# Sparse attention: head 2 weighted on ScalarE, three heads summed on GpSimd into a double-buffered score, scores up to two tiles ahead

**Profiler page.** One profiled execution on the slowest core, in us unless ns is written; L12 is line 12 of the kernel. 1 busy time (PEld: TensorE's weight loads), 2 busy tenths in 40 slices (PEclk: granted clock), 3 DMA queues, 4 the chain that ended last, 5 costly groups with the idle time before them and its releaser, 6 DMA issues. The chain is left out here.

```text
span 2266.8 us, 27508 instructions
## 1 busy us (share of the span) xinstructions
PE 1566.5 (69%) x6887; PEld 1094.1 (48%) x6887; DVE 1597.9 (70%) x4063; ACT 1106.9 (49%) x1672; POOL 919.6 (41%) x779
## 2 busy tenths in 40 slices
PE   3779963858674897476447788757677888867582
PEld 3357751324421775264234556545555565554451
DVE  5327857476621685676976999999558999976787
ACT  2315643553331564224435778756246777753254
POOL 1555760140055487214615454433135445522064
PEclk9989986979687898677769999988889999988596
DMA  7222316000012231100000000000000000000001
GB/s 272 110 66 81 99 58 242 0 0 0 1 36 71 72 101 59 75 0 1 0 37 1 0 0 0 0 0 0 1 1 1 0 0 0 0 0 1 0 0 37
DMA packets 36395, 80.67 MB, mean 36 GB/s; under 512 B 13280, under 2 KB 17376, under 8 KB 35680
## 3 DMA queue, kind: packets, MB, share of 16 engines
q1 hardware_dynamic: 25952, 56.61, 7.1%
q0 software_dynamic: 9216, 19.02, 2.6%
q10 hardware_dynamic: 1152, 4.19, 0.5%
HBM read 39.64 MB, written 40.14 MB: 35 GB/s over the span
## 5 line engine op out<-in xcount | busy, mean ns | idle before, releaser
L2606 PE MATMUL ea_p_s<-e_ikt,ea_iqs 128*128 128x512 f32 x1024 | 283.3, 419 | 53.9 <-ACT ea_relu L2681 46.4
L2681 ACT ACTIVATE ea_relu<-ea_p_s 128x1024 f32<-128x1024 f32 x256 | 250.9, 1028 | 92.0 <-PE ea_p_s L2606 85.0
L2552 POOL TENSOR_TENSOR ea_relu<-ea_relu,e_tiebreak 128x1024 f32<-128x1024 f32 x64 | 150.6, 2374 | 253.9 <-ACT ea_relu L2687 253.9
L2606 PEld LDWEIGHTS ea_p_s<-e_ikt,ea_iqs 128*128 128x128 f32 x1024 | 183.6, 191 | 137.4 <-ACT ea_relu L2681 79.5
L2767 DVE MAX8 ea_cand<-ea_score 128x8 f32<-128x64 f32 x1024 | 181.0, 263 | 7.7 <-DVE ea_score L2760 7.7
L2559 POOL TENSOR_TENSOR ea_relu<-ea_relu 128x1024 f32<-128x1024 f32 x64 | 150.4, 2371 | 0.3 <-ACT ea_relu L2687 0.3
L2612 PE MATMUL ea_p_l<-e_kt,ea_qs 128*128 128x512 f32 x256 | 123.2, 605 | 38.3 <-DVE g_x L2830 38.3
L2687 ACT ACTIVATE ea_relu<-ea_relu,ea_first_weights 128x1024 f32<-128x1024 f32 x128 | 140.1, 1151 | 0.4 <-POOL ea_first_weights L2542 0.4
L2626 PE MATMUL ea_p_l<-ea_probt,e_v 128*128 128x128 f32 x1024 | 126.6, 284 | 7.1 <-ACT ea_probt L2698 7.1
L2620 PE MATMUL ea_p_l<-g_ident,ea_prob 128*128 128x128 f32 x512 | 72.6, 303 | 85.1 <-ACT ea_prob L2691 85.1
L2626 PEld LDWEIGHTS ea_p_l<-ea_probt,e_v 128*128 128x128 f32 x1024 | 121.2, 197 | 17.2 <-ACT ea_probt L2698 16.9
(11 more groups left out here) (724 smaller groups left out, 4375.3 us busy)
## 6 DMA issues: line engine op xcount, KB each, us to landing
x_slots<-early_zeros SPq DMA_DIRECT2D x16, 650.0 KB, 6.9
y_rows<-early_zeros SPq DMA_DIRECT2D x16, 512.0 KB, 7.9
ae_rows<-x_slots SPq DMA_DIRECT2D x8, 650.0 KB, 5.3
ce_rows<-x_slots SPq DMA_DIRECT2D x8, 650.0 KB, 5.6
ae_weights<-w_top SPq DMA_DIRECT2D x16, 256.0 KB, 2.9
ce_weights<-w_top SPq DMA_DIRECT2D x16, 256.0 KB, 2.8
af_w1t<-w1t_top SPq DMA_DIRECT2D x1, 2048.0 KB, 8.6
af_w<-w_top SPq DMA_DIRECT2D x1, 2048.0 KB, 13.8
```

The costliest lines, as they stand in the source:

```text
L2552: nc.gpsimd.tensor_tensor(part, part, tiebreak[:, half * HALF:(half + 1) * HALF], ALU.add).then_inc(pooled.sem, 1)
L2606: last = nc.tensor.matmul(p_s[:, k % 2, c * GROUP:(c + 1) * GROUP], iqs[:, h, :], ikt[:, part, at:at + GROUP], start=(part == 0), stop=(pa ...
L2681: nc.scalar.activation(relu[:, k, :], p_s[:, k % 2, :], ACT.Relu).then_inc(rectified.sem, 1)
```

**Old kernel.**

| | us |
|---|---|
| time, median of 3 runs | 2263.63 (2257.76 to 2264.13) |
| the profiled execution | 2268.6, its span 2266.8 |
| VectorE (DVE) busy | 1597.9 |
| TensorE (PE) busy | 1566.5 |
| ScalarE (ACT) busy | 1106.9 |
| GpSimd (POOL) busy | 919.6 |
| attention loops of the two sequences | about 1232 to 1620 and 1670 to 2035 in the span |

**Reference program.**

```python
head_scores = jax.nn.relu(jnp.einsum('bqhd,bkd->bhqk', iq, ik))
index_scores = jnp.einsum('bhqk,bqh->bqk', head_scores, iw)
_, top_idx = jax.lax.top_k(index_scores, 32)
mask = mask.at[batch, row, top_idx].set(True)
attn_bias = jnp.where(mask, 0.0, -jnp.inf)
logits = jnp.einsum('bqd,bkd->bqk', Q, K) * scale + attn_bias
attn = jax.nn.softmax(logits, axis=-1)
attn_out = jnp.einsum('bqk,bkd->bqd', attn, V)
return attn_out @ w_o.T + b_o
```

**Patch.** ScalarE now scales heads 0, 1 and 2, and GpSimd adds the tie-break and all three into `score`, which has two buffers for alternate tiles. VectorE adds head 3 alone, and finishes the rows of the tile before after it has written the mask. TensorE computes units 0 to 3 of tile n+2 at the end of tile n's turn, units 4 and 5 of n+1 ahead of the transposes and 6 and 7 behind the product with the values, and the projection moves ahead of logits chunk 1. ScalarE's order follows, and its loop body holds four tiles; VectorE's and GpSimd's loop bodies hold two.

```diff
-        score = s.sb("score", [P, SEQ])
+        score = s.sb("score", [P, 2, SEQ])
...
+            def sum_heads(n, par, h):
+
                 for half in range(HALVES):
-                    part = relu[:, half, :]
-                    pool.wait_ge(weighed.sem, weighed.ready(FIRST * n + half))
-                    nc.gpsimd.tensor_tensor(part, part, tiebreak[:, half * HALF:(half + 1) * HALF], ALU.add).then_inc(pooled.sem, 1)
-
-            def add_second_head(n):
-                for half in range(HALVES):
-                    part = relu[:, half, :]
-                    pool.wait_ge(pooled.sem, pooled.ready(FIRST * n + half))
-                    pool.wait_ge(weighed.sem, weighed.ready(FIRST * n + 2 + half))
-                    nc.gpsimd.tensor_tensor(part, part, relu[:, 2 + half, :], ALU.add).then_inc(pooled.sem, 1)
-
-            def ahead_of(n, at_last=False):
-
-                pool.wait_ge(scored.sem, scored.ready(UNITS * n + UNITS - 1))
-                last_pair(n + 1)
-                pool.wait_ge(logits.sem, logits.free(n))
+                    part = score[:, par, side(half)]
+                    pool.wait_ge(weighed.sem, weighed.ready(STEPS * n + HALVES * h + half))
+                    if h > 0:
+                        pool.wait_ge(summed.sem, summed.ready(STEPS * n + HALVES * (h - 1) + half))
+                    nc.gpsimd.tensor_tensor(part, relu[:, HALVES * h + half, :], part if h > 0 else tiebreak[:, side(half)], ALU.add)\
+                        .then_inc(summed.sem, 1)
+
+            def body(n, par, ahead=2):
                 take_queries(n)
-                pool.wait_ge(weighed.sem, weighed.ready(FIRST * n + 3))
-                take_weights(n + 1)
-                break_ties(n + 1)
-                if not at_last:
+                if ahead > 1:
                     pool.wait_ge(scored.sem, scored.ready(UNITS * (n + 1) + 3))
                     first_pair(n + 2)
-                add_second_head(n + 1)
+                if ahead > 0:
+                    pool.wait_ge(masked.sem, masked.free(n + 1))
+                    pool.wait_ge(added.sem, added.ready(HALVES * n + 1))
+                    for h in range(EARLY):
+                        sum_heads(n + 1, 1 - par, h)
+                if ahead > 1:
+                    pool.wait_ge(scored.sem, scored.ready(UNITS * (n + 1) + UNITS - 1))
+                    last_pair(n + 2)
+                    pool.wait_ge(weighed.sem, weighed.ready(STEPS * (n + 1) + STEPS - 1))
+                    take_weights(n + 2)
 
...
-            def body(n, behind=True, ahead=True):
-                if ahead:
-                    pe.wait_ge(first_queries.sem, first_queries.ready(n + 1))
-                    score_units(n + 1, range(2))
+            def body(n, behind=True, ahead=2):
+                if ahead > 0:
+                    pe.wait_ge(last_queries.sem, last_queries.ready(n + 1))
+                    score_units(n + 1, (4, 5))
                 if behind:
                     transpose_probs(n - 1)
-                if ahead:
-                    score_units(n + 1, range(2, FIRST))
-                if behind:
                     attend(n - 1)
+                if ahead > 0:
+                    score_units(n + 1, (6, 7))
                 pe.wait_ge(queries.sem, queries.ready(n))
                 take_logits(n, (2, 3)).then_inc(late_logits.sem, 1)
-                take_logits(n, (1,))
                 if behind:
                     project(n - 1)
+                take_logits(n, (1,))
 
                 pe.wait_ge(finished.sem, finished.free(n))
                 take_logits(n, (0,)).then_inc(logits.sem, 1)
-                if ahead:
-                    pe.wait_ge(last_queries.sem, last_queries.ready(n + 1))
-                    score_units(n + 1, range(FIRST, UNITS))
+                if ahead > 1:
+                    pe.wait_ge(first_queries.sem, first_queries.ready(n + 2))
+                    score_units(n + 2, range(4))
 
...
             def rectify(n, units):
                 for k in units:
                     act.wait_ge(scored.sem, scored.ready(UNITS * n + k))
-                    if k < HALVES:
-                        act.wait_ge(added.sem, added.free(FIRST * n + k))
-                    elif k < FIRST:
-                        act.wait_ge(pooled.sem, pooled.free(FIRST * n + k))
+                    if k < STEPS:
+                        act.wait_ge(summed.sem, summed.free(STEPS * n + k))
                     else:
-                        act.wait_ge(added.sem, added.free(FIRST * n + k - FIRST))
+                        act.wait_ge(added.sem, added.free(HALVES * n + k % 2))
                     nc.scalar.activation(relu[:, k, :], p_s[:, k % 2, :], ACT.Relu).then_inc(rectified.sem, 1)
 
             def weigh(n, h):
                 act.wait_ge(weights_in.sem, weights_in.ready(n))
                 for k in range(HALVES * h, HALVES * h + HALVES):
                     act.wait_ge(rectified.sem, rectified.ready(UNITS * n + k))
-                    nc.scalar.activation(relu[:, k, :], relu[:, k, :], ACT.Copy, scale=first_weights[:, h:h + 1]).then_inc(weighed.sem, 1)
+                    nc.scalar.activation(relu[:, k, :], relu[:, k, :], ACT.Copy, scale=early_weights[:, h:h + 1]).then_inc(weighed.sem, 1)
 
...
-            def body(n, behind=True, ahead=True):
-                rectify(n, range(FIRST, UNITS))
+            def body(n, behind=True, ahead=2):
                 if behind:
                     exponentials(n - 1)
-                if ahead:
-                    rectify(n + 1, range(2))
+                if ahead > 0:
+                    weigh(n + 1, 1)
                 if behind:
                     keep_transposed(n - 1)
-                if ahead:
-                    weigh(n + 1, 0)
-                    rectify(n + 1, range(2, FIRST))
+                if ahead > 0:
+                    rectify(n + 1, (4, 5))
+                    weigh(n + 1, 2)
                 if behind:
                     keep_output(n - 1)
-                if ahead:
-                    weigh(n + 1, 1)
-
-            rectify(0, range(2))
+                if ahead > 0:
+                    rectify(n + 1, (6, 7))
+                if ahead > 1:
+                    rectify(n + 2, (0, 1))
+                    weigh(n + 2, 0)
+                    rectify(n + 2, (2, 3))
+
...
             body(0, behind=False)
-            with act.Fori(1, N - 1) as n:
-                body(n)
-            body(N - 1, ahead=False)
+            body(1)
+            with act.Fori(0, (N - 4) // 4) as i:
+                for k in range(4):
+                    body(4 * i + k + 2)
+            body(N - 2, ahead=1)
+            body(N - 1, ahead=0)
...
+            def add_last_head(n, par):
+                for half in range(HALVES):
+                    part = score[:, par, side(half)]
+                    dve.wait_ge(rectified.sem, rectified.ready(UNITS * n + UNITS - HALVES + half))
+                    dve.wait_ge(summed.sem, summed.ready(STEPS * n + STEPS - HALVES + half))
+                    nc.vector.scalar_tensor_tensor(part, relu[:, STEPS + half, :], weight(n, IH - 1), part, ALU.mult, ALU.add)\
+                        .then_inc(added.sem, 1)
+
...
-                for k in range(FIRST, UNITS):
-                    h, half = divmod(k, 2)
-                    part = score[:, half * HALF:(half + 1) * HALF]
-                    step = FIRST * n + k - FIRST
-                    dve.wait_ge(rectified.sem, rectified.ready(UNITS * n + k))
-                    if h == 2:
-                        dve.wait_ge(pooled.sem, pooled.ready(FIRST * n + 2 + half))
-                    else:
-                        dve.wait_ge(added.sem, added.ready(step - 2))
-                    nc.vector.scalar_tensor_tensor(part, relu[:, k, :], weight(n, h), relu[:, half, :] if h == 2 else part,
-                                                   ALU.mult, ALU.add).then_inc(added.sem, 1)
-
-                dve.wait_ge(added.sem, added.ready(FIRST * n + FIRST - 1))
+                add_last_head(n, par)
+                dve.wait_ge(added.sem, added.ready(HALVES * n + 1))
...
-                    if behind and r == 1:
-                        finish_rows(n - 1)
...
-                nc.vector.tensor_scalar(prob[:, :], score[:, :], best[:, 7:8], -MASKED, ALU.is_lt, ALU.mult).then_inc(vdone, 1)
+                nc.vector.tensor_scalar(prob[:, :], score[:, par, :], best[:, 7:8], -MASKED, ALU.is_lt, ALU.mult).then_inc(vdone, 1)
+                if behind:
+                    finish_rows(n - 1)
...
-            select(0, behind=False)
-            with dve.Fori(1, N) as n:
-                select(n)
+            select(0, 0, behind=False)
+            with dve.Fori(0, (N - 2) // 2) as i:
+                select(2 * i + 1, 1)
+                select(2 * i + 2, 0)
+            select(N - 1, 1)
```

More of the change, by code:

```diff
@@ L2476, in attention_select @@
     HALVES = 2
-    FIRST = 4
+    EARLY = 3
+    STEPS = HALVES * EARLY
     SPAN = 64
```

(117 more changed lines are left out.)

**Outcome.** The kernel now needs 1.7% more time.

| | before | after |
|---|---|---|
| time, median | 2260.7 us (4 runs) | 2297.86 us (4 runs) |
| ratio | | 1.0167, 95% interval 1.0151 to 1.0183 |
| the profiled execution, its span | 2268.6, 2266.8 | 2299.09, 2297.3 |
| VectorE busy | 1597.9 | 1551.1 |
| ScalarE busy | 1106.9 | 1151.7 |

The kernel became slower by about 37 us, though VectorE, the busiest engine, lost 47 us of work.

A forecast was written before the change was run, and what follows sets the result against it. It took the ScalarE and TensorE cycle as the bound: 26 steady tiles +36 us, last tiles -6 and starts +2 each half, about 5 us hidden by VectorE's slack, in sum about +22: 2285 us, range 2245 to 2315.

The forecast's parts named there:

- ScalarE and TensorE set the pace: Attention loop, exponential to exponential: this cycle of 21.26 us gets longer, 22.6 to 23.1, ScalarE still idling about 4 us.
- the rival that the added work is the cost: Rival from the follow-up runs: the added work of ScalarE and GpSimd, not the order, is the cost; no chance given.
- A steady tile costs 1.4 us more, 36 us in all: Steady tiles of the attention loop: each costs 1.4 us more, and 26 of them add 36 us.
- 2.0 for scores 6 and 7: Between the product with the values (attend) and the logits: a pair of scores adds 2.0 us to the cycle.
- a stall of 1.1: The stall of 1.14 us until VectorE finishes the rows goes, since another logits chunk covers it.
- 2.1 for the scaling: After the last logits, before the next exponential: a scaling among the relus adds 2.1 us to the cycle.
- the table load: ScalarE's table load of 1.28 us goes; if run once in four tiles, 1.0 us is saved in the first half.
- a short wait: A wait of 0.4 us between ScalarE's relus goes from the cycle.
- The starts cost 2 us each: Start of each half: it waits for three heads on GpSimd, 2 us more each half.
- The last two tiles save 6 us a half: End of each half: the last two tiles run without work ahead, 6 us less each half.
- VectorE's slack hides 5 us of the tile that selects again: The one tile that selects again: VectorE's slack hides about 5 us of it.
- GpSimd stays under the pace with 14 us of sums: GpSimd gets 14 us of sums per tile and stays under VectorE's possible pace of about 18.7 us.

**Why the prediction was right, and where its terms were off.**

The forecast was slower, 2285 us in a range of 2245 to 2315; 2297.86 us was measured, against 2260.7 before. A tile is 128 queries; each of the two sequences, or halves, has 16. A steady tile is one from the middle of a half, and its length is the time from one exponential of ScalarE to the next.

**Main cause.** The change gives VectorE less to do and yet lengthens two other things. The first is the cycle from one exponential to the next through ScalarE and TensorE, which VectorE's work had only just covered. In a steady tile it grew from 21.2 us to 22.2, because the new order puts scores 6 and 7 between the product with the values and the logits, and a scaling among the relus that follow. Scores 6 and 7 (1.93 us) fill a wait of 1.53 us for VectorE that stood there before, so from the product to the scores behind the logits it is 8.8 us instead of 8.7; from these scores to the next exponential, where the scaling of head 0 stands now, it is 7.3 us instead of 6.3. (With scores 6 and 7 put back ahead of the product, the first relu of the tile two ahead came 14.8 us after the exponential instead of 16.5, but ScalarE then waited 3.0 us for its weights behind GpSimd's sums, and the kernel took 2337.1 us.) With head 2 given back to VectorE and the new order kept, the tile still took 22.2 us and the kernel 2286.7 us; with scores 6 and 7 put back ahead of the product as well (and the weights copied early), the tile took 21.3 us and the kernel 2268.4 us, against 2262.6 of the kernel before in that comparison. The second part is the start of each half, 10 to 11 us longer: the first tile waits for three heads on GpSimd, and the first exponential stands behind work for two more tiles. With two heads on GpSimd and the new order the starts were 4.2 and 4.3 us shorter.

TensorE's clock isn't the cause of the longer tile, though its mean granted clock in steady tiles was 0.99 to 1.00 (of 2.4 GHz) before and 0.96 after. A changed tile with a clock of 0.92 and one with 0.99 take 22.21 and 22.23 us; in the first the transposes took 2.75 us instead of 1.97, and TensorE still waited 1.15 us for ScalarE behind them.

**ScalarE and TensorE set the pace (right).** It was read that their cycle was as long as VectorE's 21.15 us and would become longer, 22.6 us, with ScalarE still idle about 4 us a tile. The tile came to 22.2 us, with 0.73 and 3.62 us of idle time. The mechanism holds, also against the rival that the added work is the cost: with head 2 back on VectorE, ScalarE had 2.1 us less of scaling in the tile and waited 2.10 us for the product instead, VectorE's masks were all undisturbed at 1.28 us, and the tile stayed at 22.2 us.

**A steady tile costs 1.4 us more, 36 us in all (too large).** It cost 0.8 us in the first half and 1.1 in the second: from exponential 0 to 13 the halves took 11.6 and 12.9 us longer, 24.5 together. The terms of the forecast for one tile add to 23.2 us, and 22.6 was put below them without a term for the difference. Of the stretches, exponential to product came out as forecast in the first half (+0.3 us; -0.1 in the second). From the product to the scores behind the logits +0.9 was forecast (2.0 for scores 6 and 7, less a stall of 1.1); it was +0.2 to +0.5 in the first half, as the stall was 1.4 us in every other tile, and +0.1 to +0.2 in the second, where it was 1.5. From there to the exponential +0.7 was forecast (2.1 for the scaling, less the table load and a short wait); it was +0.2 in the first half and +1.0 in the second, which had no table load to lose.

**The starts cost 2 us each (the term that failed).** They cost 10.9 and 10.1 us. Only GpSimd's third sum was counted, against VectorE's two sums saved. In the first half VectorE had the first tile ready 41.8 us after GpSimd's first copy, 6.2 later than before: its first sum came 6.4 us later behind three heads on GpSimd. The exponential started another 5.3 us after that (0.5 before), because the relus and scalings of two more tiles stood ahead of it on ScalarE. In them ScalarE waited 4.69 and 1.36 us for weights that GpSimd copies behind its sums. With the weights copied early the starts were 3.1 and 2.3 us shorter, but the next tile was late instead and the kernel no faster (2305.2 us, ratio 1.0177 against 1.0167): GpSimd's sums then ran beside VectorE's mask, which took 3.45 us instead of 1.28, and the exponential waited 2.87 us for VectorE. Of the 21.0 us, 8.5 went with the third head. With scores 6 and 7 ahead of the product and the weights copied early as well, the starts took 39.0 and 38.5 us, another 6.9 less, but the second exponential came 3 and 5 us later behind the first. The rest wasn't split further.

**The last two tiles save 6 us a half (near).** They saved 7.6 and 7.9.

**VectorE's slack hides 5 us of the tile that selects again (wrong, small).** The two tiles around it took 66.0 us before and 68.5 after, about as much above two normal tiles as before (23 us before, 24 after). Nothing was hidden.

**GpSimd stays under the pace with 14 us of sums (right by amount, and not enough).** It never set the pace of a steady tile in the changed kernel. But with three heads on GpSimd, scores 6 and 7 put back ahead of the product and the weights copied early, its sums made VectorE's mask 3.3 us long on the mean of the first half, and tiles of 24.6 us stood among tiles of 20.9 (2305.2 us in all). So the time saved on VectorE could not be cashed in by mending the order alone.

**A drain was left out.** From the last exponential to the last row each half took 2.2 us more. In the first half the product with the values is 3.84 us long before and 5.81 after; TensorE's mean granted clock was 0.79 in that stretch before (14 us) and 0.68 after (16 us), of 2.4 GHz. Windows of both stretches, before and then after (busy time of the engines, then the clock):

```profile
1599.00:1613.00 14.00, 7.74 (x50) 7.12 (x50) 1.70 (x6) 5.48 (x6) 0.00 (x0) 0.79 0.00 1
```

```profile
1610.00:1626.00 16.00, 9.97 (x50) 9.19 (x50) 1.57 (x4) 4.90 (x6) 0.00 (x0) 0.68 0.00 0
```

So the direction was right by its mechanism, and the nearness of the time is partly luck, as errors of both signs met. The forecast was 21 us too low for starts and drains, 7 too high from exponential 0 to 13 (36 less 5 forecast, 24.5 measured) and 4 too high for the last tiles. Its terms add to 23 us where it says 22.

**What to carry to other kernels.**

Taking work off the busiest engine gains only where no other cycle is as long: measure the distance from one instruction to its next occurrence on every engine in the loop, and walk the waits of each, before moving work. When engines run further ahead, count the first tile by itself; here the work ahead of the first exponential grew with the depth, and the loop of 16 tiles, run twice, paid for it twice. If work goes to GpSimd, look at which VectorE instructions will run at the same time, for an engine with idle time can still hold up another.

**What the runs showed of the hardware.**

VectorE's mask (one input of 2048 columns) depends on what GpSimd does when it starts. Two neighbouring tiles of the changed kernel, from the timeline:

```profile
1383.00 1.28 DVE L2802 TENSOR_SCALAR ea_prob<-ea_score,ea_best 128x2048 f32<-128x2048 f32 x1
...
1383.37 5.48 POOL L2561 TENSOR_TENSOR ea_score<-ea_relu,ea_score 128x1024 f32<-128x1024 f32 x2 [1.04 <-ACT ea_relu L2698]
...
1405.60 5.67 POOL L2561 TENSOR_TENSOR ea_score<-ea_relu,ea_score 128x1024 f32<-128x1024 f32 x2 [1.05 <-ACT ea_relu L2698]
1405.62 3.45 DVE L2802 TENSOR_SCALAR ea_prob<-ea_score,ea_best 128x2048 f32<-128x2048 f32 x1
```

Where the mask starts first it takes 1.28 us and GpSimd's pair of sums 5.48 instead of 4.7; where the sum starts 0.02 us earlier, the mask takes 3.45 us, 2.2 us more, which is nearly one sum (2.4 us). The one that starts second waits. VectorE's search for maxima (MAX8), which runs beside GpSimd's sums too, is hardly held up: 32 of them took 5.71 us beside two pairs of sums, and 5.48 in the kernel before in the last tile of a half, where GpSimd had nothing left to do. The mean of the 32 masks went from 1.28 us to 2.23, which the page shows as VectorE's work:

```profile
L2802 DVE TENSOR_SCALAR ea_prob<-ea_score,ea_best 128x2048 f32<-128x2048 f32 x32 | 71.4, 2232 | 0.0
```

In the changed kernel that cost nothing in a steady tile, as VectorE then waits for the projection anyway (1.42 us behind a long mask, 3.98 behind a short one). The Trainium skill, "SBUF — State Buffer", section "SBUF: two separate sides", says of the port pair shared by VectorE and GpSimd that it is an exclusive lock and not a split of bandwidth. By the same section, whichever starts first keeps the pair for the whole instruction; on VectorE's side that concerns an instruction in a mode with two ports, or one with two inputs in SBUF against a GpSimd instruction that reads SBUF. The trace agrees for the mask, with 3.45 us against 1.28; which mode the mask runs in no run here shows.

ScalarE's table loads differed between two passes through the same code: in the attention of the kernel before there were 14, each 1.28 us long, all in the first half and none in the second, and the changed kernel had one in all. They hardly count in the time: a steady tile before the change took about 21.4 us in the first half and 21.2 in the second.
